# ODE stage: the order of ScalarE's two waits before it reads finished sums

## The edit

In ScalarE's loop the wait for the seeds moves from ahead of the wait for the first half of the sums to behind it, in both layers; the wait for hsum at e = 0 moves behind both. The second half has one wait, as before. No other engine's program is touched.

```diff
                         for e, c in enumerate((2, 0, 0, 1)):
-                            wait(act, "seed2", e, w)
                             for n, q in enumerate(GROUPS):
                                 wait(act, "u1", G * (e - 1) + n + 1, w)
+                                if n == 0:
+                                    wait(act, "seed2", e, w)
                                 for x in (H1[:, 0], h1):
                                     sg.up(act.activation(mb(cols(x[:, :, 0], q)), sums(p1[:, q[0]:q[-1] + 1]), ACT.Tanh, scale=factor[c]), "h1")
-                            if e == 0:
-                                wait(act, "hsum", 0, w)
-                            wait(act, "seed1", e + 1, w)
                             for n, q in enumerate(GROUPS):
                                 wait(act, "u2", G * e + n + 1, w)
+                                if n == 0:
+                                    wait(act, "seed1", e + 1, w)
+                                if n == 0 and e == 0:
+                                    wait(act, "hsum", 0, w)
                                 for x in (H2[:, 0, :, 0], h2[:, e, :, 0]):
                                     sg.up(act.activation(mb(cols(x, q)), sums(p2[:, q[0]:q[-1] + 1]), ACT.Tanh, scale=scale), "h2")
```

## The program it belongs to

```python
def _mlp(y, W1, b1, W2, b2, W3, b3):
    h = jnp.tanh(y @ W1.T + b1)
    h = jnp.tanh(h @ W2.T + b2)
    return h @ W3.T + b3

def _rk4_step(y, dt, params):
    f = lambda z: _mlp(z, *params)
    k1 = f(y)
    k2 = f(y + dt / 2 * k1)
    k3 = f(y + dt / 2 * k2)
    k4 = f(y + dt * k3)
    return y + dt * (k1 + 2 * k2 + 2 * k3 + k4) / 6
```

## The kernel as it stood

| | before |
|---|---|
| median of 3 runs | 7372.07 us (7369.66 to 7379.48) |
| span of the profiled execution | 7376.7 us |
| PE busy | 6682.2 us (91%) |
| PE weight loads busy | 6110.6 us (83%) |
| VectorE busy | 3566.4 us (48%) |
| ScalarE busy | 3007.4 us (41%) |
| GpSimd busy | 1240.7 us (17%) |
| mean granted TensorE clock | 0.923 |

### One profiled run, no edit

The page is one execution under the profiler, slowest core; times in us unless marked ns, Lnnn a source line. Parts: engine busy times, 40 slices in busy tenths (PEclk is TensorE's granted clock), DMA queues, the critical chain, the costliest instruction groups (busy, mean ns, idle before and its releaser), DMA issues. The chain is left out here.

```text
span 7376.7 us, 411549 instructions
## 1 busy us (share of the span) xinstructions
PE 6682.2 (91%) x201629; PEld 6110.6 (83%) x160745; DVE 3566.4 (48%) x16946; ACT 3007.4 (41%) x18258; POOL 1240.7 (17%) x5232
## 2 busy tenths in 40 slices
PE   7884899999999999999999999999999996638885
PEld 3221899999999999999999999999999995437774
DVE  5544444444444444444444444444444444449997
ACT  3331333333333333333333333333333332338885
POOL 1000122222222222222222222222222220010001
PEclk8785999999999999999999999999999997669887
DMA  1000000100010001000100000000100000013331
GB/s 51 1 20 33 4 5 5 45 5 5 5 45 5 5 5 45 5 5 5 45 5 5 5 24 26 5 5 5 45 5 5 5 24 4 0 67 124 124 125 67
DMA packets 44972, 187.20 MB, mean 25 GB/s; under 512 B 7155, under 2 KB 27318, under 8 KB 33030
## 3 DMA queue, kind: packets, MB, share of 16 engines
q1 hardware_dynamic: 38662, 145.18, 5.1%
q0 software_dynamic: 4480, 15.38, 0.6%
HBM read 122.93 MB, written 37.62 MB: 22 GB/s over the span
## 5 line engine op out<-in xcount | busy, mean ns | idle before, releaser
L854 PE MATMUL p<-H,W 128*128 128x28 f16 x130816 | 5296.0, 175 | 53.0 <-issue 24.2
L854 PEld LDWEIGHTS p<-H,W 128*128 128x128 f16 x130816 | 5129.0, 96 | 122.3 <-issue 54.0
L833 PE MATMUL p<-L,W 128*128 128x28 f16 x40880 | 3272.6, 174 | 27.0 <-issue 27.0
L1015 DVE TENSOR_TENSOR_SCAN L<-H,h 128x16 f16<-128x16 f16 x8176 | 1570.0, 192 | 2995.6 <-ACT h L941 1767.3
L854 PE MATMUL p<-L,W 128*128 128x28 f16 x24528 | 2406.1, 177 | 3.4
L854 PEld LDWEIGHTS p<-L,W 128*128 128x128 f16 x24528 | 1480.2, 96 | 6.2 <-DVE L L1015 6.1
L941 ACT ACTIVATE H<-p 128x8 f16<-128x8 f32 x4088 | 744.9, 182 | 1677.8 <-PE p L854 1354.5
L948 ACT ACTIVATE H<-p 128x8 f16<-128x8 f32 x4088 | 743.5, 182 | 1659.8 <-PE p L854 1365.4
L941 ACT ACTIVATE h<-p 128x8 f32<-128x8 f32 x4088 | 704.9, 173 | 3.6
L948 ACT ACTIVATE h<-p 128x8 f32<-128x8 f32 x4088 | 703.9, 173 | 0.0
L807 POOL TENSOR_TENSOR twice<-r 128x16 f32<-128x16 f32 x511 | 110.7, 217 | 2278.6 <-DVE r L1024 2278.6
(11 more groups left out here) (380 smaller groups left out, 4621.2 us busy)
## 6 DMA issues: line engine op xcount, KB each, us to landing
e_W<-w_scaled SPq DMA_DIRECT2D x23, 2304.0 KB
e_W<-w_scaled SPq DMA_DIRECT2D x23, 1152.0 KB, 5.3
raw_f<-in_spline SPq DMA_DIRECT2D x21, 1024.0 KB, 6.8
w_scaled<-raw_f SPq DMA_DIRECT2D x7, 2304.0 KB, 9.1
w_scaled<-raw_f SPq DMA_DIRECT2D x7, 1152.0 KB, 11.2
raw<-in_spline POOLq DMA_DIRECT2D x3, 1024.0 KB, 6.7
rows_in<-zeros POOLq DMA_DIRECT2D x4, 768.0 KB, 12.3
e_xs<-rows_in SPq DMA_DIRECT2D x12, 256.0 KB, 5.7
```

The lines of the kernel that those rows point to most:

```text
L833: return pe.add_instruction(mybir.InstMatmult(name=nc.get_next_instruction_name(), engine=pe.engine, ins=[pe.lower_ap(x), pe.lower_ap(weig ...
L854: ins = pe.matmul(wide(out[:, m]), weights, x[:, :, columns, 0], start=False, stop=(left[m] == 0 and part != "hl"), skip_group_check=True)
L1015: sg.up(dve.tensor_tensor_scan(flat(cols(L[:, 0], GROUPS[n])), flat(cols(H[:, 0], GROUPS[n])), flat(cols(h, GROUPS[n])), -1.0, ALU.mult, A ...
```

## Expected

The prediction took PE as nearly full, idling roughly 0.05 us per product, with ScalarE's start setting both gaps. 4088 products x 0.038 us = 155 us saved gave 7215 us, range 7150 to 7400 us.

## Measured

Run time went down by 0.8%.

| | before | changed |
|---|---|---|
| median of 4 runs | 7374.31 us | 7316.59 us (7311.11 to 7322.8) |
| ratio | | 0.992, 95% interval 0.9906 to 0.9934 |
| span of the profiled execution | 7376.7 us | 7317.0 us |
| mean granted TensorE clock | 0.923 | 0.924 |

The kernel became 0.8% faster, by 58 us; 155 us were forecast.

A forecast was written before the change was run, and what follows sets the result against it.

The forecast's parts named there:

- the first half's sums cost some 50 ns more as the second wait: ScalarE, first half: finished sums reach H in 260 ns with two waits, 210 with one; reordering brings H up to 50 ns earlier.
- The strongest way to the other side: ScalarE: one more wait worked off behind the release adds about 30 ns each time, 123 us, 7495 us; slower given 0.27.
- the 50 ns belong to PE's stream of further matmuls: Second half of the opposing case, first half's sums: the 50 ns come from PE's further matmuls, not from the waits.
- PE can use 25 to 50 ns per product: PE's gaps at H and L: of H's up to 50 ns, PE uses 25 to 50; 0.038 us per product entered the sum.
- in the second layer the seed takes back a part: Second layer's first half: the seed lands just ahead of the sums and takes back part of the gain; no separate size given.

## Review

### Why the direction was right and the size wrong

The main cause of the measured gain: the tanh activation that reads the first half of the sums now carries the wait for these sums itself, where before a separate instruction ahead of it did. It starts 0.212 and 0.231 us after the last matmul (first and second layer) instead of 0.271 and 0.276. Of these 45 to 59 ns only some 13 reach the loop's period (1.293 to 1.280 us on average), because the low part L of the second half then arrives last. The kernel is 0.8% faster, 7316.59 us against 7374.31.

Point by point:

- **That the first half's sums cost some 50 ns more as the second wait: right, with 60 ns measured.** It was read from 260 ns with two waits against 210 ns with one in the trace of before, and from VectorE's seed instruction, which has its late wait first and idles no longer (35 ns) than the one with a single wait (34 ns). On the chip, an additional and long satisfied wait at the second half made the kernel 7556.45 us when it stood ahead of the wait for the sums and 7302.64 us when it stood behind. With the same number of instructions (415630), the order alone makes 254 us. The records of the trace show what the order changes: the activation names the wait that is first in the source, and a separate record ahead of it the other (4081 of 4088 products in either kernel). Before, that record names the sums, begins 0.209 us after the last matmul and lasts 17 ns, and the activation follows 45 ns behind it.
- **The strongest way to the other side, one more wait to be worked off behind the release, so slower (7495 us): wrong.** It took the waits for instructions in the order of the source. The sums are now waited for by the activation itself, and the separate wait for the seed stands ahead of it (in the first layer it begins 0.246 us before H). Its second half, that the 50 ns belong to PE's stream of further matmuls, is refuted too: in the changed kernel the same matmuls follow the first half, and the first layer's H starts 0.212 us after its sums instead of 0.271.
- **That PE can use 25 to 50 ns per product: wrong, and this is the step that failed.** It used some 13, where the sum had put in 38. The sum looked at PE's gaps at the first half's H and at its L, and not at the next thing PE waits for. The second half's L had 0.025 us to spare (0.085 us from its scan's end to PE's block, against 0.059 where PE waits). With H earlier, PE starts each product sooner and meets that L at its bound, and the chain through the second half, from PE's last matmul over ScalarE and VectorE back to PE, has not become shorter. Of the 0.025 us to spare some 0.013 are lost again, as the four matmuls behind the wait take 0.263 instead of 0.250 us. So seven products in eight gained mostly 10 ns; the eighth, the second layer of a step's first evaluation, gained 30: its activation has three waits, and before the change two of them, the sums' among them, stood in the separate instruction, which took 38 ns instead of 17. Without the wait for the second half's L the changed kernel took 7250.87 us, while the kernel before did not move with the same edit (7369.7 us against 7365.5 beside it): the limit exists only since the change.
- **That in the second layer the seed takes back a part: right, and underrated.** In the changed kernel the second layer's H starts 0.095 us after the end of seed1, and it starts 0.094 us after it in the run without the second half's L, where the profile names the seed as the releaser. The separate wait for the seed bears this out: in the changed kernel the second layer's H starts 0.062 us after the beginning of that instruction, about the least that was seen in any run (0.059), so that H had waited for nothing else; at e = 0, where it names hsum too and begins 0.83 us before H, H starts 45 ns after its end. In the first layer H starts 0.246 us after its beginning. So the second layer was held by the seed at about the same place as by L. With that L gone and seed1 written ahead of the second half's scan, the kernel took 7200.39 us, and undisturbed products 1.235 us. This is 169 us below the kernel before beside it (7369.89) and near the forecast of 155, but it took the removal of both further limits: the agreement is not to the forecast's credit.

### What to carry to other kernels

Where an instruction on the critical path waits for several semaphores, look in the trace's records which wait the instruction names itself and which a separate record ahead of it, and try the order in which the one that comes last is its own. Here a separate wait that was released last cost 0.06 us (0.271 against 0.212 us from the last matmul to H), and the activation's own was the first in the source in 4081 of 4088 products. Before multiplying a gain by the number of rounds, list the slack of every handover in the loop, not only the one that is relieved: the smallest slack of the others caps the gain, here 0.025 us at the second half's L, and some 0.05 us at the seed in the second layer. A handover's slack is read by comparing its time with the same handover where the engine is known to wait (0.085 against 0.059 us at that L; 0.15 against 0.095 us from the seed's end to H).

### What had not been expected of the hardware

- ScalarE's separate wait instruction cost nothing where it had been passed early (7302.64 us with 4081 more of them, against 7316.59, the ratios to before being 0.9915 and 0.992), and 0.06 us where it was the last to be released: 17 ns for itself and 45 from its end to the activation. With two waits in it, it took 38 ns for itself in the kernel before. In the changed kernel, where these are hsum and seed1, it lasts 787 ns (median): it begins 0.748 us before seed1's end and ends 38 ns after it.
- After a wait for L that PE had to sit out (changed kernel), the four matmuls of that block span 0.263 us, instead of 0.250 in the kernel before.
- In the changed kernel's second layer the seed's end to the activation takes 0.095 us through the separate wait, 62 ns of them from the beginning of that instruction where it names the seed alone, against 0.059 us from a VectorE scan's end to PE's matmul that waits for it.
